# 24 products with an unread result between the experts and the first late scores of a decoder kernel

### What does this kernel compute?

```python
x = x + _L0_attn_ref(_layernorm(x), ...)      # "alibi"
x = x + _L0_xattn_ref(_layernorm(x), ctx_1024, ...)  # "cross"
x = x + _L0_ffn_ref(_layernorm(x), ...)       # "moe": 1 shared and 8 routed experts
x = x + _L1_attn_ref(_layernorm(x), ...)      # "late"
x = x + _L1_xattn_ref(_layernorm(x), ctx_1024, ...)  # "slots"
x = x + _L1_ffn_ref(_layernorm(x), ...)       # "quant"

def _L1_attn_ref(content, Wq, Wk, Wv):        # 16 heads of 8
    Q, K, V = ...
    scores = jnp.einsum('bqhd,bkhd->bhqk', Q, K) / math.sqrt(HEAD_DIM)
    alpha = jax.nn.softmax(scores, axis=-1)
    alpha = jnp.where(causal, alpha, 0)       # masked after the softmax
    return jnp.einsum('bhqk,bkhd->bqhd', alpha, V).reshape(b, n, d)
```

### Which lines change?

A helper `warm` issues a number of products of the 128 x 128 identity with 512 columns of the queries, over all 128 rows, into the first bank of the first bank pair. Nothing reads this result; the scores overwrite it later. 24 of them are put at four places between the end of the experts and the first late step, behind a wait for the bank pair.

```diff
@@ -1800,6 +1800,12 @@
                 down(B - 1, EXPERTS - 1)
                 maxima(LATE, 2)
 
+            def warm(times):
+
+
+                for _ in range(times):
+                    nc.tensor.matmul(pair_bank[:, 0, 0], ident16, Qr[:, 1], start=True, stop=True)
+
             def slots():
@@ -1952,9 +1958,14 @@
             for n in range(LATE):
                 step(n)
             moe()
+            pe.wait_ge(sm["s_free"], UNITS_AT["late"] + CREDIT)
+            warm(4)
             maxima(LATE, 3)
+            warm(8)
             maxima(LATE + 1, 0)
+            warm(8)
             turn_maxima(LATE)
+            warm(4)
             select_q(LATE + 2)
             for n in range(LATE, 3 * GROUPS):
                 step(n)
```

### What does the profiler show before the change?

How to read it: one execution, slowest core, us unless ns; L and a number is a source line. 1 busy time by engine, 2 the same in 40 slices (tenths; PEclk the granted TensorE clock), 3 DMA queues, 4 the chain that set the end, 5 groups by cost and what they waited for, 6 DMA issues and landing times.

```text
span 933.5 us, 17734 instructions
## 1 busy us (share of the span) xinstructions
PE 795.5 (85%) x7042; PEld 405.9 (43%) x7045; DVE 668.4 (72%) x1513; ACT 547.7 (59%) x797; POOL 339.3 (36%) x422
## 2 busy tenths in 40 slices
PE   2799999998998888899999688878888869999555
PEld 0355555555555545556565323323333323343224
DVE  4877777776555647888888858888888824545697
ACT  3265655565666655544555166767768667668454
POOL 2434344432244554200000024445554640531654
PEclk9999999999999989999999759999999997999857
DMA  9100000001000000000000000000000000000001
GB/s 258 69 2 1 1 1 2 1 1 52 1 2 1 2 1 2 1 1 1 1 1 1 1 1 2 1 1 2 2 2 2 2 1 1 0 1 0 0 1 46
DMA packets 3905, 10.97 MB, mean 12 GB/s; under 512 B 1110, under 2 KB 1622, under 8 KB 3491
## 3 DMA queue, kind: packets, MB, share of 16 engines
q1 hardware_dynamic: 3824, 9.83, 3.3%
HBM read 8.78 MB, written 1.05 MB: 11 GB/s over the span
## 4 chain that ended last, share of the span: by engine, by line
PE 57%; DVE 22%; ACT 10%; issue 5%; POOL 4%; DMA 1%; SPq 0%; POOLq 0%; DVEq 0%; ACTq 0%
PE sum_bank L1672 14%; PE pair_bank L1446 9%; DVE Mneg L1151 9%; PE ring_bank L1446 8%; PE ring_bank L1591 8%; PE sum_bank L1446 5%; PE pair_bank L1623 3%; ACT probs L774 3%; POOL ex L569 2%; DVE stats L1005 2%; PE ring_bank L1681 2%; ACT O L725 2%; PE ring_bank L1606 1%; POOL probs L638 1%; PE pair_bank L1850 1%
## 5 line engine op out<-in xcount | busy, mean ns | idle before, releaser
L1151 DVE TENSOR_REDUCE Mneg<-ring_bank 128x1 f16<-128x512 f32 (+3 forms) x576 | 304.9, 573 | 69.5 <-PE ring_bank L1591 35.8
L774 ACT ACTIVATE probs<-pair_bank 128x1024 f32<-128x1024 f32 (+2 forms) x256 | 240.8, 970 | 84.9 <-PE pair_bank L1627 33.3
L630 POOL TENSOR_TENSOR diag<-probs,seen 128x256 f32<-128x256 f32 x128 | 93.5, 731 | 113.1 <-ACT probs L774 112.7
L584 POOL TENSOR_TENSOR probs<-Kf,c 128x2048 f16<-128x2048 f16 (+1 forms) x32 | 68.9, 2153 | 168.3 <-DVE Kf L1141 108.8
L1591 PE MATMUL ring_bank<-probs,Qr 128*128 128x77 f16 (+4 forms) x512 | 95.6, 253 | 15.0 <-DVE Mneg L1151 9.2
L1591 PE MATMUL ring_bank<-Kf,Qr 32*128 32x512 f16 x256 | 80.2, 407 | 32.4 <-DVE Mneg L1151 22.7
L1672 PE MATMUL sum_bank<-probs,Vone 128*9 128x128 f32 (+4 forms) x1024 | 92.7, 446 | 2.9 <-ACT probs L774 2.2
L538 POOL TENSOR_TENSOR rstd<-rstd,half 128x4 f32<-128x4 f32 x24 | 24.4, 1017 | 183.1 <-DVE rstd L1025 182.8
L832 ACT ACTIVATE probs<-pair_bank 128x512 f32<-128x512 f32 x72 | 42.6, 594 | 59.1 <-PE pair_bank L1446 59.1
L1623 PE MATMUL pair_bank<-Qf,probs 128*128 128x512 f16 (+4 forms) x320 | 74.0, 319 | 0.5 <-ACT probs L774 0.5
L1591 PEld LDWEIGHTS ring_bank<-probs,Qr 128*128 128x128 f16 x512 | 45.5, 98 | 56.2 <-issue 21.1
(11 more groups left out here) (274 smaller groups left out, 1653.8 us busy)
## 6 DMA issues: line engine op xcount, KB each, us to landing
stage<-w_split_dram SPq DMA_DIRECT2D x1, 2304.0 KB, 16.2
w<-w_down_dram SPq DMA_DIRECT2D x1, 1152.0 KB, 5.2
x<-x_in_dram SPq DMA_DIRECT2D x4, 256.0 KB, 4.1
out_dram<-x SPq DMA_DIRECT2D x4, 256.0 KB, 2.1
c<-k_dram SPq DMA_DIRECT2D x1, 641.0 KB, 5.6
diag<-pen_in_dram SPq DMA_DIRECT2D x1, 616.0 KB
w<-penT_in_dram SPq DMA_DIRECT2D x1, 616.0 KB
we<-w_slots_dram SPq DMA_DIRECT2D x1, 576.0 KB, 18.1
```

What stands on the lines that cost most here:

```text
L584: nc.gpsimd.tensor_tensor(alone[:, n % NG, :, 0:kw], Kf[:, n % NG, 0:kw].unsqueeze(1).to_broadcast([P, GH, kw]), c16[:, K_HEAD:K_HEAD + GH ...
L630: nc.gpsimd.tensor_tensor(diag[:, u], probs[:, u].rearrange("p (r c) -> p r c", r=2)[:, :, k * P:(k + 1) * P], seen[:].unsqueeze(1).to_bro ...
L774: nc.scalar.activation(probs[:parts, (i * units + u) % slots].rearrange("p (a b) -> p a b", a=2)[:, :, 0:width], pair[:, :, 0:width], ACT. ...
L1151: last_part = nc.vector.tensor_reduce(Mneg[:, i % 2, t:t + tiles, 32 * g + M_ROW], bank[:, c:c + tiles * w].rearrange("p (t k) -> p t k", ...
```

### How long did it take before?

| what | value |
|---|---|
| median of 3 runs | 937.64 us (934.11 to 937.92) |
| profiled execution, its own time | 935.62 us |
| span of the profiled execution | 933.5 us |
| PE (TensorE matmul) busy | 795.5 us, 85% |
| DVE (VectorE) busy | 668.4 us, 72% |
| ACT (ScalarE) busy | 547.7 us, 59% |
| POOL (GpSimd) busy | 339.3 us, 36% |
| chain that ended last, by engine | PE 57%, DVE 22%, ACT 10%, issue 5%, POOL 4% |

### What happened to the run time?

New time over old: 1.0035, so close to no change.

| what | before | after |
|---|---|---|
| median of 20 runs each | 937.5 us (933.93 to 940.39) | 940.67 us (935.47 to 944.8) |
| ratio to before, 95% interval | | 1.0035 (1.0021 to 1.0049) |
| span of the profiled execution | 933.5 us | 938.8 us |
| mean granted clock of the profiled execution | 0.949 | 0.955 |
| PE busy | 795.5 us | 796.7 us |

The account below looks back on a forecast made before the run. Around the change TensorE was taken to be held by waits for VectorE's maxima and a half clock, not its own work alone. 2.3 us lost against about 4 won gave 1.5 us faster: 936.0 us, range 931.5 to 941.0.

Parts of the forecast that it names:

- the wait for the bank pair costs nothing: Ahead of the new products: the bank pair is free, so the new wait should cost nothing.
- the first four products fit into a gap: The first four of 24 products fit TensorE's 1.60 us gap ahead of the maxima at 533.00 us.
- the first late scores are put off by 2.3 us if the clock stays up, 4 to 6 us if it falls first: First late group: delay from the added products, about 5.0 us for all 24 at full clock, some 10 us at half.
- The sum: Whole kernel: 2.3 us lost to the delay, about 4 us won, net 1.5 us faster.
- about 4 us come back once the clock holds: First late group: three value blocks at 1.05 us each, about 2 us in other products, some 5 us, part hidden.
- the products bring the clock back: First late group, at half clock before: value blocks of 2.25 us could take 1.20 us if the clock then holds.
- The strongest way to the other side: The 1.28 us table load ahead of the first exponentials starves TensorE, the clock falls again: about 940 us; no own chance given.

### Why was the prediction wrong?

**The cause.** The kernel is slower because 16 of the 24 products stand in TensorE's order ahead of the turned maxima of the first late group, for which its queries and so its scores wait, and TensorE has next to no idle time there; eight of them also stand ahead of maxima for which VectorE sat idle. They put off the turned maxima by 4.5 us: 20.96 and 21.00 us after the fourth maxima unit of that group in two traces of the change, 16.58, 16.29 and 16.52 us in three traces without these 16. Counted from the twelfth unit, the last ahead of the place of the change, it is 11.41 and 11.22 us with the change, and 7.07 to 7.08 us in all four traces that do not have the 16 there, one of which had the clock at full until 534 us. Moved into earlier waits of TensorE, the same 24 products made the kernel faster, 935.01 against 937.97 us (ratio 0.9974, 0.9953 to 0.9995).

The clock gives back only part: up to the last turned maxima of the late groups the change is 3.0 us longer (231.87 us as the mean of two traces, 228.88 us of three), close to the 3.2 us between the medians. So, by these five traces, about 1.5 us of the 4.5 came back. The other executions, too, speak against a loss that comes from the clock. Of those whose mean granted clock is on record, the ones between 0.952 and 0.956 took 940.3 us with the change (median of 21) and 934.6 us before (median of 14); and the change has the higher clock on the whole, 0.954 against 0.950 in the median.

**That the wait for the bank pair costs nothing, and that the first four products fit into a gap.** Nothing that was measured speaks against either: the wait alone gave a ratio of 1.0017 (0.9993 to 1.0042), the wait with the first four 1.0001 (0.9984 to 1.0018).

**That the first late scores are put off by 2.3 us if the clock stays up, 4 to 6 us if it falls first.** This is the step that failed. The sum took 2.3 us, and 4.5 us were measured: the first scores start 22.58 us after the fourth maxima unit, 18.06 us before. The second number was right; the first was never put to the test, and its working is not given: the 20 products behind the gap take 4.2 us even at the 0.21 us that the prediction counts for each at full clock. The clock was misread as well. The prediction has it sink from full between 528 and 532 us, but it had been low for most of the 8 us before (windows of the kernel before; the last number but two is the clock):

```profile
520.00:524.00 4.00, 2.72 (x28) 2.02 (x25) 3.10 (x9) 0.00 (x0) 0.00 (x0) 0.54 0.01 4
524.00:528.00 4.00, 3.52 (x28) 2.58 (x28) 2.42 (x6) 0.00 (x0) 0.00 (x0) 0.60 0.00 0
```

In one trace of the change the clock was at full for the first four products and fell right behind them, in the other it was at half from 530 us on already. In both the next eight ran at half speed; in the first they took 3.52 us, and VectorE idled for 2.88 us. With the eight behind them, 1.83 us at full clock, the chain got 5.35 us longer, and maxima at the higher clock took about 1 us off. The last four, behind the turned maxima, matter little: the first exponentials come 3.72 us after the turned maxima, 3.58 us in the trace before, at half clock, and 3.15 us in the trace with the first 12 products only.

**That about 4 us come back once the clock holds.** This is the other half of the miss, since only about 1.5 us came back. In the first two late groups of the two traces compared first it holds: 30.75 us instead of 34.87, with blocks of 24 value products at 1.20 instead of 2.25 us. But the prediction took one trace, with the clock down to 557 us, for the rule. With the wait alone the clock came back between 550 and 551 us with no new product at all, and these two groups took 32.78 us. And the trace before and the one with the first four products only, whose clock was low to 558 and 559 us, had no fall of the clock in the other thirteen groups (177.2 us), while all the other six had one or two (179.9 to 180.3 us), the kernel with the products moved into TensorE's waits among them. What the change wins early against an execution like these two, it does not keep. Whether the early return makes the later falls likelier stays open: the kernel with products on 32 rows had its clock down to 560 us and fell later all the same, and one or two traces of a kernel can't tell.

**That the products bring the clock back.** In the traces they do: the clock is at full again at 539 and 538 us with the change and at 541 us with its first 12 products, but only behind 550, 557 and 558 us in the three traces without the last 20. With the same products on 32 rows it stayed at half to 560 us, next to nothing came back in the first two late groups (34.61 us, 34.87 us before), and the time was 943.83 against 937.97 us.

**The strongest way to the other side.** It named 940 us, and 940.67 us was measured, but by another path, so that the number agrees by luck. The load of ScalarE's table ahead of the first exponentials was to leave TensorE short of work and let the clock fall; the clock held at 1.00 through the load and fell only behind it, for some 3.5 us. That fall is a small part of the loss, with one block of value products at 1.96 instead of 1.20 us; the half-speed products ahead of it, 3.52 us, are the large one. The range, 931.5 to 941.0 us, held the time by 0.3 us, but the way was the other one: 1.5 us faster was forecast, 3.2 us slower measured.

### What carries over to other kernels?

Work that is put in only to hold the clock up is paid for wherever the engine is being waited for, and free where the engine itself waits: count the idle time at each place, by the rows, at the clock that holds when the work begins, not the one that it is to bring. A stretch of low clock in one trace is one execution's; before its whole length is booked as a gain, look at a second trace.

### What did the runs show of the hardware?

A busy TensorE did not bring the clock back. In the trace before, TensorE was busy for 17.50 of the 20 us from 536 to 556 us, with a granted clock of 0.50 throughout, 1.2 GHz, and with products on 32 rows for 14.01 of 16 us, also at 0.50. In the trace before this was mostly products with 32 rows or into 9 columns:

```profile
536.00:556.00 20.00, 17.50 (x119) 5.13 (x119) 12.01 (x20) 12.62 (x16) 6.31 (x10) 0.50 0.00 1
```

From 625 to 630 us of the same trace TensorE was busy for less, 3.41 of 5 us, and the clock was at 1.00. With the products on 128 rows the clock rose to 1.00, 2.4 GHz, near 539 us in one trace and 538 us in the other. The Trainium skill, page "TensorE: Matmul & The Clock Gate", section "Part 1: The HAM clock gate", says that a hardware block sets the clock "based on how busy the PE has been recently". The busy time that the profile shows does not bear this out here: 17.50 of 20 us at 0.50, 3.41 of 5 us at 1.00.

Executions of the same instructions differ by more than the change is worth: the traces reach the fourth maxima unit of the first late group between 518.90 and 522.78 us in the seven traces in which nothing differs ahead of it, a spread of 3.9 us.
